# Order of VectorE's operations in one edge step of a graph network: leaky operation first, block take's second part last

**Trace summary.** The page is one execution under the profiler, slowest core; times in us unless marked ns, Lnnn a source line. Parts: engine busy times, 40 slices in busy tenths (PEclk is TensorE's granted clock), DMA queues, the critical chain, the costliest instruction groups (busy, mean ns, idle before and its releaser), DMA issues.

```text
span 2536.6 us, 63029 instructions
## 1 busy us (share of the span) xinstructions
PE 2061.6 (81%) x23505; PEld 1661.9 (66%) x23506; DVE 1904.0 (75%) x3203; ACT 1110.8 (44%) x1954; POOL 1489.9 (59%) x1444
## 2 busy tenths in 40 slices
PE   2466649875977667777787999999999999999996
PEld 0233329875977545556565778777877788777875
DVE  8766668668233569988989787878878888888786
ACT  3566650111011133333333456555665556565554
POOL 1677777003777015554555567666776667676776
PEclk9999999887988779999999899999999999999998
DMA  6111111000211112232222334333333334333332
GB/s 231 20 25 20 25 25 27 2 1 4 29 26 22 42 47 85 89 95 90 86 85 89 118 114 131 122 113 114 126 126 114 114 119 134 112 115 114 128 124 65
DMA packets 229867, 207.07 MB, mean 82 GB/s; under 512 B 135939, under 2 KB 144387, under 8 KB 228587
## 3 DMA queue, kind: packets, MB, share of 16 engines
q1 hardware_dynamic: 216299, 196.33, 25.8%
q0 software_dynamic: 13312, 7.27, 1.3%
HBM read 151.39 MB, written 52.13 MB: 80 GB/s over the span
## 4 chain that ended last, share of the span: by engine, by line
PE 52%; DVE 23%; ACT 10%; issue 9%; POOL 3%; ACTq 2%; DVEq 1%; DMA 0%; SPq 0%; POOLq 0%
PE e_ps L1369 13%; PE agg_ps L1163 12%; PE z_ps L1361 7%; PE agg_ps L1389 7%; PE agg_ps L1409 7%; ACT adj L1060 7%; DVE adj L2022 4%; DVE adj L2016 3%; DVE adj L2043 3%; DVE adj L2033 2%; POOL adj L767 2%; PE z_ps L1429 1%; DVE adj L2066 1%; DVE outs L1829 1%; PE e_ps L1452 1%
## 5 line engine op out<-in xcount | busy, mean ns | idle before, releaser
L772 POOL TENSOR_TENSOR adj<-adj 128x512 bf16<-128x512 f32 x410 | 457.3, 1115 | 307.5 <-ACT adj L951 307.5
L767 POOL TENSOR_TENSOR adj<-adj 128x512 f32<-128x512 f32 x410 | 455.2, 1110 | 280.7 <-ACT adj L946 275.3
L738 POOL DMA_INDIRECT slots<-staged,slot_at x416 | 452.1, 1087 | 190.7 <-issue 130.7
L946 ACT ACTIVATE adj<-adj 128x512 bf16<-128x512 f32 x410 | 258.3, 630 | 545.2 <-DVE adj L2016 545.2
L1369 PE MATMUL e_ps<-adj 128*128 128x128 f32 x3280 | 461.0, 284 | 26.3 <-DVE adj L2022 18.3
L1369 PEld LDWEIGHTS e_ps<-adj 128*128 128x128 f32 x3280 | 401.9, 193 | 73.1 <-DVE adj L2022 63.1
L2008 DVE TENSOR_TENSOR adj<-e_ps,adj 128x512 f32<-128x512 f32 x410 | 282.4, 689 | 198.7 <-PE e_ps L1369 196.4
L1163 PE MATMUL agg_ps<-parts,adj 128*128 128x194 bf16 (+1 forms) x3750 | 339.3, 253 | 67.0 <-ACT parts L1091 67.0
L1409 PEld LDWEIGHTS agg_ps<-adj 128*128 128x128 fp8e4 x3280 | 272.4, 100 | 184.9 <-issue 178.3
L1389 PE MATMUL agg_ps<-adj 128*128 128x64 bf16 x9840 | 377.8, 193 | 0.0
L1163 PEld LDWEIGHTS agg_ps<-parts,adj 128*128 128x128 bf16 (+1 forms) x3750 | 331.6, 101 | 70.5 <-ACT parts L1091 67.9
(11 more groups left out here) (267 smaller groups left out, 2042.1 us busy)
## 6 DMA issues: line engine op xcount, KB each, us to landing
adj<-turned_attr SPq DMA_DIRECT2D x164, 256.0 KB, 3.0
adj<-hot_sources SPq DMA_DIRECT2D x164, 256.0 KB, 3.5
adj<-hot_targets_in SPq DMA_DIRECT2D x164, 256.0 KB, 2.7
slots<-cat SPq DMA_DIRECT2D x8, 1394.0 KB, 17.7
adj<-slots SPq DMA_DIRECT2D x41, 272.0 KB, 3.2
turned_attr<-adj SPq DMA_DIRECT2D x41, 256.0 KB, 3.4
hot_sources<-adj SPq DMA_DIRECT2D x41, 256.0 KB, 2.0
hot_targets_in<-adj SPq DMA_DIRECT2D x41, 256.0 KB, 2.0
```

The costliest lines, as they stand in the source:

```text
L738: nc.gpsimd.indirect_dma_start(out=slots, out_offset=bass.IndirectOffsetOnAxis(ap=slot_at[:, t:t + 1], axis=0), in_=staged[:, k % 2, j, :] ...
L767: nc.gpsimd.tensor_tensor(rest_u[:, u % 2, :, :], msg_u[:, u % 2, :, :], parts_u[:, u % 3, :, 0, :], ALU.subtract).then_inc(rest_done, 1)
L772: nc.gpsimd.tensor_tensor(parts_u[:, u % 3, :, 2, :], rest_u[:, u % 2, :, :], parts_u[:, u % 3, :, 1, :], ALU.subtract).then_inc(low_done, 1)
```

**Old kernel.**

| | us |
|---|---|
| median of 3 runs | 2537.63 (2536.77 to 2539.43) |
| the profiled execution, its time | 2538.56 |
| its span in the trace | 2536.6 |
| TensorE busy | 2061.6 (81%) |
| VectorE busy | 1904.0 (75%) |
| GpSimd busy | 1489.9 (59%) |
| ScalarE busy | 1110.8 (44%) |

**Reference program.**

```python
for l in range(5):
    h = _leaky(x @ W1[l] + b1[l]) @ W2[l] + b2[l]
    e = _leaky(edge_attr @ We1[l] + be1[l]) @ We2[l] + be2[l]   # per edge
    msg = h[src] * e * dot_scale[l]
    agg = jax.ops.segment_sum(msg, dst, num_segments=n)
    out = x + agg * res_w[l]
    mu = jnp.mean(out, axis=-1, keepdims=True)
    var = jnp.mean(jnp.square(out - mu), axis=-1, keepdims=True)
    x = (out - mu) * jax.lax.rsqrt(var + LN_EPS) * ln_g[l] + ln_b[l]
```

**Patch.** Four things that VectorE does in a step change places; nothing is added, removed or changed in itself. Before: bias sum of unit s+1, second part of a block's take, leaky operation of unit s+2, later the product of unit s. After: leaky operation of s+2, bias sum of s+1, later the product of s, and then the second part of the take.

```diff
                         if s in taken_at:
                             take_sums(taken_at[s])
                         if spreads and s % 2 == 1:
                             hot_sources_of(g)
+                        if 0 <= s + 2 < ALL_STEPS:
+                            leaky_edges(s + 2)
                         if 0 <= s + 1 < ALL_STEPS:
                             e_sum(s + 1)
-                        if s in taken_at:
-                            add_sums(taken_at[s])
-                        if 0 <= s + 2 < ALL_STEPS:
-                            leaky_edges(s + 2)
                         if spreads:
                             hot_sources_of(g + s % 2)
                         if 0 <= s + 1 < STEPS:
                             hot_targets(s + 1)
                         if 0 <= s < ALL_STEPS:
                             product(s)
+                        if s in taken_at:
+                            add_sums(taken_at[s])
                         if spreads and s % 2 == 0:
                             hot_sources_of(g + 1)
```

**Estimate beforehand.** The prediction took the lengthened loop over VectorE and ScalarE to bound the later edge layers: 0.25 us x 328 steps is 82 us, plus 2 us in the first layer, together 84 us of loss: 2622 us, range 2570 to 2655.

**Outcome.** Run time went up by 3.3%.

| | before | after |
|---|---|---|
| median | 2537.36 us (2536.77 to 2539.43, 4 runs) | 2620.95 us (2620.15 to 2623.14, 4 runs) |
| ratio | | 1.0331, 95% interval 1.0319 to 1.0343 |
| span of the profiled execution | 2536.6 us | 2618.1 us |

A forecast was written before the change was run, and what follows sets the result against it.

The forecast's parts named there:

- The mechanism: Four later edge layers: the bias sum comes behind the leaky operation, lengthening a VectorE-ScalarE loop from 2.98 to 3.6-3.67 us.
- two terms of the sum: Later edge layers: 0.25 us x 328 steps, 82 us of loss; first edge layer: 2 us of loss.
- The collision: VectorE's leaky operation beside GpSimd's rest, both from SBUF alone: 1.11 us against a mean of 0.79; should recur.
- the step of the argument: Later layers' loop: 3.2 us with GpSimd out of the way, but the rest starts from the same product, so collision recurs.
- The 3.2 us: Length claimed for the later layers' loop where GpSimd is out of the way, against a step of 3.37 us.
- the link: ScalarE's queue: high part of s, needing product s, runs before the bias that the leaky operation of s+3 needs.
- The loop: Later edge layers, product to next product through ScalarE and VectorE: from 2.98 us to 3.6-3.67 us, over the step.
- The loss per step: Later edge layers: 3.62 less 3.37 gives 0.25 us a step, 82 us over 328 steps.
- 2 us of loss: First edge layer, where one-hot builds fill most of the gap: 2 us added to the loss.
- The strongest rival: Later layers: no collision, loop stays 3.2 us, TensorE regains 0.19 us in most steps, about 2490 us; chance of faster 0.12.

**Why the prediction was right.**

The forecast was a loss of 84 us, to 2622 us. Measured were 2620.95 us, a loss of 83.6 us with a ratio of 1.0331 (1.0319 to 1.0343). The mechanism was right in the main; that the number is so near is luck, as two terms of the sum were off by 14 and 15 us in opposite directions.

**Main cause.** In the four later edge layers the new order puts the bias sum into a loop of waits over three engines: VectorE's product of a unit, ScalarE's high part and then its bias for the unit three further on, VectorE's leaky operation, its bias sum, and the next product. In the changed kernel's trace one such loop takes 3.58 us and the mean of 248 is 3.63, with no slack where one engine waits for the other. The mean step of these layers, by the count of products, went from 3.32 to 3.61 us; 0.293 us in 328 steps are 96 us of loss. Before, the bias sum ran while ScalarE was at its high part and bias, in time that VectorE had anyway, and TensorE's work made most of the chain of waits (68% from 1870 to 2200 us, 11% after).

The two parts of the change were also run alone. With only the leaky operation moved ahead, and the add of a block's take left between it and the product, the kernel took 2796.5 us in one run; the stretch from leaky operation to product was 2.38 us in a step with an add and 1.62 us in one without, and the mean step rose to 4.07 us. With only the take's second part moved behind the product it took 2516.5 us. So the swap of leaky operation and bias sum costs 104 us where the add is out of the way and 260 us where it isn't, and the add's move is worth 20 us in the old order and 176 us in the new one.

**The collision.** The prediction said that without the hold-up by GpSimd's rest (the message less its high part, L767) the loop would be 3.2 us, under the step, and that the hold-up would recur. It had one loop to go by, and in the kernel before only 22 of 98 leaky operations took over 0.9 us; in the changed kernel 69 of 91 did, all of them started while the rest ran, and the mean went from 789 to 1009 ns. So the step of the argument held, with one loop as its evidence. In the changed kernel with the leaky operation reading one of its two inputs from PSUM (its lower branch then lacks the bias) it took 692 ns with GpSimd's rest running beside it, and the kernel took 2534.2 us, 87 us less. With both inputs in SBUF it takes the same 0.69 us when it misses the rest, so it isn't the PSUM read that makes it short. The Trainium skill, "SBUF — State Buffer", section "Who interferes with whom", states that a VectorE instruction with two SBUF inputs contends with a GpSimd instruction that reads SBUF, and that one with at most one SBUF input, outside the two-port modes, doesn't. The trace agrees: 1.11 us against 0.69 us with GpSimd's rest started about 0.54 us ahead in both.

The 3.2 us held for a loop with nothing else in it: one took 3.16 us in the PSUM run. In the mean that run's loops took 3.41 us, since ScalarE's work for node groups often stands between high part and bias. That is no shorter than the old step. By the times of the layers the run takes back 74 of the 95 us that the four later layers lost; whether the rest belongs to the loop or to a wait that this run adds, told below, stays open. The prediction said that ScalarE's work for node groups partly replaces the collision, and it does: the changed kernel's 63 loops of 248 with a short leaky operation lasted 3.72 us, and the 185 with a long one 3.60.

**ScalarE's place in it.** The prediction named the order of ScalarE's queue, the bias behind the high part, as the link. With the bias put ahead of the high part the changed kernel took 2489.7 us, and with the leaky operation put back behind the bias sum 2498.1 us: the swap that cost 104 us gained 8 us. Only a part of that is the link itself. In the later layers the swap's price fell from 0.33 to 0.13 us a step, 110 to 44 us. The 44 us remain where GpSimd's rest, 1431 ns long, ScalarE's middle part and GpSimd's low part make 3.27 of the 3.44 us of the step; that they set the step is read from the trace and was not tested by a run. The first layer gives 52 us back, for a cause that was not tried.

**The terms of the sum.** The loop was put at 3.6 to 3.67 us, and the mean was 3.63. The loss per step was put at 0.25 us, 82 us in all, and was 0.293 us, 96 us: the step before was taken from one stretch (98 in 330 us, 3.37) that was slower than the mean of the four layers (3.32). For the first layer the prediction added 2 us of loss; it gained about 13 us. This is the step that failed, in sign, and it made up for the other. With only the take's second part moved the first layer gained 8 us, so most of the gain comes with that part. What in it makes the layer faster was not tried.

**The other side.** The strongest rival was that the collision doesn't recur, so that the loop stays at 3.2 us and the time falls to 2490 us. It did recur. With the collision taken away by the PSUM read the kernel took 2534 us and not 2490. Two things speak in that run: the loop, at 3.41 us in the mean, and a wait of its own, as TensorE's next z has to wait for the leaky operation there (14.8 us in 96 steps). What the order would give with no collision and no new wait stays open.

**What to carry to other kernels.**

Before an operation is moved ahead in an engine's queue, follow the loop of waits round all the queues and ask what ran in the idle time that it now ends: an operation that filled a wait for nothing is paid in full once it stands behind that wait. A loop shorter than the step costs nothing, so compare its length, collisions included, with the step that the busiest engine sets. A loop seen once isn't the mean: look how often the long form occurs, and what else stands in the queues on its way. A change of two parts is worth splitting, each part alone and each without the other: here the take's second part behind the product was 0.8% faster alone and lay hidden under the swap's loss, and once the swap was made it was worth 176 us, as it took the add out of the loop.

**What was not expected of the hardware.**

The collision shows in both engines, and in these traces its price is a longer instruction and no idle time. With ScalarE's bias moved ahead of the high part, GpSimd's rest took 1431 ns in the mean, where it took 1117 in the kernel before, beside a leaky operation of 1105 ns. In the timeline of that run (start us, duration us, instruction, idle before) the leaky operation starts while the low part runs and is long, and the next rest starts while the leaky operation runs and is long too. The likely reading is that each waits for the one before it:

```profile
1907.52 1.09 POOL L772 TENSOR_TENSOR adj<-adj 128x512 bf16<-128x512 f32 x1 [0.74 <-ACT adj L951]
...
1908.05 1.10 DVE L2022 SCALAR_TENSOR_TENSOR adj<-adj 128x512 f32<-128x512 f32 x1 [0.73 <-ACT adj L940]
...
1908.61 1.49 POOL L767 TENSOR_TENSOR adj<-adj 128x512 f32<-128x512 f32 x1
```
